# Seven of 48 weight splits given to GpSimd during attention, in a ViT block with a mixture of experts

### Which function is being tuned?

```python
def reference(x, ...):
    h = einsum('bnd,ed->bne', patches(x), W_proj) + b_proj + pos_emb      # 32 x 36 x 256, patch 768
    # attention: 16 heads of 16, causal, weights 1 + s + s*s/2
    n = layernorm(h)
    q, k, v = heads(n @ Wq.T) * 16 ** -0.5, heads(n @ Wk.T), heads(n @ Wv.T)
    s = q @ k.T
    a = where(causal, 1 + s + 0.5 * s * s, 0)
    h = h + (merge(a @ v / (sum(a) + 1e-6))) @ Wo.T
    # mixture of experts: E = 8, K = 2, hidden 704; shared expert, hidden 384
    n = layernorm(h)
    top_w, top_i = top_k(softmax(n @ gate_w.T), 2)
    y = 0
    for e in range(8):
        y = y + comb[:, e] * ((silu(n @ w1[e]) * (n @ w3[e])) @ w2[e])
    return h + y + (silu(n @ sw1) * (n @ sw3)) @ sw2
```

### What does the change do?

GpSimd splits chunks 10 to 16 in three passes (scale in place, copy to float16, subtract), from seven new stage buffers that lie where the patches were. SyncE loads them when the patch projection is done, between chunks 2 and 3. Thirteen chunks are left beside the shared tiles and 18 beside the first seven blocks. The stage buffers, the loads' places in the queue and the counts waited for follow from that; `w_lo` and `w_hi` count only the chunks that VectorE and ScalarE split.

```diff
--- before.py
+++ after.py
@@ -44,13 +44,14 @@
 POS = ((0, 1, 0), (1, 3, 1), (3, 6, 2), (6, 9, 4))
 CHUNKS = E * 6
 IN_ATTENTION = 10
-IN_SHARED = (0, 0, 2, 3, 3, 3, 3, 2, 2)
-IN_BLOCK = (2, 2, 3, 3, 3, 3, 2, 1, 1)
-STAGES = 16
+ON_POOL = range(IN_ATTENTION, IN_ATTENTION + 7)
+IN_SHARED = (0, 0, 1, 2, 2, 2, 2, 2, 2)
+IN_BLOCK = (2, 2, 3, 3, 3, 3, 2)
+STAGES = 23
 HP = PD // 2
-STAGE_OF = ((0, 1, 2) * 3 + (0,) + (3, 4, 5, 6, 7, 0, 1, 2) + (11, 12, 13, 14, 15) + (3, 4, 5, 6, 7, 0, 1, 2)
-            + (11, 12, 13, 14, 15) + 2 * (8, 9, 10, 0, 1, 2))
-LOADS_AT = ((39, 40), (41,), (), (42, 43, 44), (45, 46, 47))
+STAGE_OF = ((0, 1, 2) * 3 + (0,) + tuple(range(16, 23)) + (3, 4, 5, 6, 7, 11, 12) + (0, 1, 2) + (13, 14, 15)
+            + (3, 4, 5, 6, 7, 11, 12) + (0, 1, 2) + (8, 9, 10) + (0, 1, 2) + (8, 9))
+LOADS_AT = ((37, 38), (39, 40, 41), (42,), (43,), (44, 45), (46, 47))
 AHEAD = 4
 
 
@@ -95,6 +96,8 @@
         later = early[:, WEXP:2 * WEXP]
         gate_b = later[:, 0:2 * TILES * (BLOCKS + 1)].rearrange("p (j b) -> p j b", j=2 * TILES)
         rhs_b = later[:, 512:512 + PARTS * TILES * BLOCKS].bitcast(BF16).rearrange("p (j b v) -> p j b v", j=2 * TILES, v=PARTS)
+        TABLES = 1664 + TILES * P
+        mid = experts[:, 4 * 2 * WEXP:6 * 2 * WEXP].bitcast(F32)
         hot_p = later[:, 1664:1664 + TILES * P].bitcast(BF16).rearrange("p (j q) -> p j q", j=2 * TILES)
         shared_w = sb("shared_w", [P, SW])
         xa = sb("xa", [P, DC * GPAD])
@@ -193,7 +196,7 @@
                   "pool_step ident_s consts fw_hi fw_lo h_mm h_res st ag sd rs xh x_tr x_hi x_lo "
                   "qk_mm qk_ev v_mm v_ev s_mm sq a_rdy o_mm o_raw o_turn o_r o_n oT_mm oT_s pad_z probs_z "
                   "op_mm op_res st2 ag2 sd2 rs2 xh2_s x2_tr x2_f lg_mm rt ex_s pre_mm sel_s ramp_s hot_s table_mm row_s x2_out blk_s "
-                  "shared_in g_mm g_act g_mul y_mm y_add x2_hi x2_lo x_t0 x_t1 h_t0 h_t1 h_t2 bg0 bg1 ba0 ba1 bm0 bm1 "
+                  "shared_in g_mm g_act g_mul y_mm y_add x2_hi x2_lo x_t0 x_t1 h_t0 h_t1 h_t2 pw_scaled pw_hi pw_lo bg0 bg1 ba0 ba1 bm0 bm1 "
                   "bh_hi bh_lo last_tr last_hi last_lo by_mm by_ev acc_init acc_add pb_add").split():
             s(n)
 
@@ -221,8 +224,12 @@
         stages = [stage[:, 0], stage[:, 1], stage_third] + [
             early[:, i * STAGE:(i + 1) * STAGE] for i in range(5)] + [
             shared_w[:, i * STAGE:(i + 1) * STAGE] for i in range(3)] + [
-            later[:, i * STAGE:(i + 1) * STAGE] for i in range(5)]
-        assert 5 * STAGE <= WEXP and len(stages) == STAGES and len(STAGE_OF) == CHUNKS
+            later[:, i:i + STAGE] for i in (TABLES, TABLES + STAGE, 0, STAGE, 2 * STAGE)] + [
+            mid[:, i * STAGE:(i + 1) * STAGE] for i in range(5)] + [
+            mid[:, 2 * WEXP - (i + 1) * STAGE:2 * WEXP - i * STAGE] for i in range(2)]
+        assert 3 * STAGE <= TABLES and TABLES + 2 * STAGE <= WEXP and WEXP + TILES * D <= 2 * WEXP - 2 * STAGE
+        assert 5 * STAGE <= WEXP and TILES * PD <= 2 * WEXP - 2 * STAGE
+        assert len(stages) == STAGES and len(STAGE_OF) == CHUNKS
 
         def stage_of(i):
             return STAGE_OF[i]
@@ -239,9 +246,13 @@
         def expert_at(e, half, off, size):
             return experts[:, bass.ds(e * (2 * WEXP) + (half * WEXP + off), size)]
 
+        def in_order(n):
+            return n - len([i for i in ON_POOL if i < n])
+
         def load_chunk(sp, i):
             if before(i):
-                sp.wait_ge(s("w_lo"), before(i)[-1] + 1)
+                assert before(i)[-1] not in ON_POOL
+                sp.wait_ge(s("w_lo"), in_order(before(i)[-1]) + 1)
             for rows, k, lo, hi, src in expert_chunk(i)[2]:
                 sp.dma_start(staged(i)[rows, lo:hi].rearrange("p (k n) -> p k n", k=k),
                              src).then_inc(s(f"stage_in{stage_of(i)}"), 16)
@@ -249,27 +260,29 @@
         def chunk_hi(act, i):
             off, size, _ = expert_chunk(i)
             act.wait_ge(s(f"stage_in{stage_of(i)}"), arrived(i))
+            if i == 4 * 6:
+                act.wait_ge(s("pw_lo"), len(ON_POOL))
             if i == 6 * 6:
-                act.wait_ge(s("w_lo"), 28)
+                act.wait_ge(s("w_lo"), in_order(35))
             if i == 7 * 6:
-                act.wait_ge(s("w_lo"), 36)
+                act.wait_ge(s("w_lo"), in_order(37))
             nc.scalar.activation(expert_at(i // 6, 0, off, size), staged(i)[:, 0:size], ACT.Copy,
                                  scale=WS).then_inc(s("w_hi"), 1)
 
         def chunk_lo(dve, i):
             off, size, _ = expert_chunk(i)
-            dve.wait_ge(s("w_hi"), i + 1)
+            dve.wait_ge(s("w_hi"), in_order(i) + 1)
             nc.vector.scalar_tensor_tensor(expert_at(i // 6, 1, off, size), staged(i)[:, 0:size], WS,
                                            expert_at(i // 6, 0, off, size), ALU.mult, ALU.subtract).then_inc(s("w_lo"), 1)
 
         def beside_tile(T):
-            first = IN_ATTENTION + sum(IN_SHARED[:T])
+            first = ON_POOL[-1] + 1 + sum(IN_SHARED[:T])
             return range(first, first + IN_SHARED[T])
 
         def beside_block(b):
             first = CHUNKS - sum(IN_BLOCK[b:])
             return range(first, first + IN_BLOCK[b])
-        assert IN_ATTENTION + sum(IN_SHARED) + sum(IN_BLOCK) == CHUNKS
+        assert IN_ATTENTION + len(ON_POOL) + sum(IN_SHARED) + sum(IN_BLOCK) == CHUNKS
 
         def tokens(T):
             return slice(T * P, (T + 1) * P)
@@ -290,7 +303,12 @@
                 for i, (lo, hi, after) in enumerate(POS):
                     if after == T:
                         sp.dma_start(hres[:, lo:hi, :], pos_rows[:, lo:hi, :]).then_inc(s(f"pos_in{i}"), 16)
-            for i in range(IN_ATTENTION):
+            for i in range(3):
+                load_chunk(sp, i)
+            sp.wait_ge(s("h_mm"), TILES)
+            for i in range(IN_ATTENTION, IN_ATTENTION + 7):
+                load_chunk(sp, i)
+            for i in range(3, IN_ATTENTION):
                 load_chunk(sp, i)
             for i, w in enumerate((sw1, sw3)):
                 sp.dma_start(shared_w[:, i * DC * SHID:(i + 1) * DC * SHID].rearrange("p (k n) -> p k n", k=DC),
@@ -303,15 +321,17 @@
                 sp.wait_ge(s(f"x_in{b % AHEAD}"), 16 * (b // AHEAD) + 16)
                 sp.dma_start_transpose(xT[:, b % 2], xblk[:, b % AHEAD, :]).then_inc(s(f"x_t{b % 2}"), 16)
 
-            for i in range(10, 36):
-                if i == 10:
+            for i in range(IN_ATTENTION + 7, 37):
+                if i == 17:
                     sp.wait_ge(s("o_mm"), GROUPS)
-                elif i == 17:
+                elif i == 22:
+                    sp.wait_ge(s("oT_mm"), GROUPS)
+                elif i == 26:
                     sp.wait_ge(s("x2_out"), 16 * TILES)
                     sp.wait_ge(s("x2_f"), TILES)
-                elif i == 18:
+                elif i == 27:
                     sp.wait_ge(s("table_mm"), 1)
-                elif i == 26:
+                elif i == 30:
                     turn_x(0)
                     turn_x(1)
                 load_chunk(sp, i)
@@ -322,8 +342,6 @@
                     sp.wait_ge(s("by_mm"), b - 2)
                 sp.dma_start_transpose(hlT[:, b % 3], hl[:, b % 2, :]).then_inc(s(f"h_t{b % 3}"), 16)
             sp.wait_ge(s("y_mm"), TILES)
-            for i in range(36, 39):
-                load_chunk(sp, i)
             for b in range(BLOCKS - 1):
                 if b + 2 < BLOCKS:
                     turn_x(b + 2)
@@ -413,6 +431,17 @@
             step(nc.gpsimd.memset(xh2[:, 0, :], 0.0))
             pool.dma_start(acc[TOK:TOK + P, :], xh2[:, 0, :]).then_inc(s("zero_done"), 16)
             pool.dma_start(x2d[TOK:TOK + P, :], xh2[:, 0, :].bitcast(F16)).then_inc(s("zero_done"), 16)
+
+            for n, i in enumerate(ON_POOL):
+                off, size, _ = expert_chunk(i)
+                pool.wait_ge(s(f"stage_in{stage_of(i)}"), arrived(i))
+                nc.gpsimd.tensor_scalar(staged(i)[:, 0:size], staged(i)[:, 0:size], WS, None,
+                                        ALU.mult).then_inc(s("pw_scaled"), 1)
+                pool.wait_ge(s("pw_scaled"), n + 1)
+                nc.gpsimd.tensor_copy(expert_at(i // 6, 0, off, size), staged(i)[:, 0:size]).then_inc(s("pw_hi"), 1)
+                pool.wait_ge(s("pw_hi"), n + 1)
+                nc.gpsimd.tensor_tensor(expert_at(i // 6, 1, off, size), staged(i)[:, 0:size],
+                                        expert_at(i // 6, 0, off, size), ALU.subtract).then_inc(s("pw_lo"), 1)
 
             for T in range(TILES):
                 pool.wait_ge(s("x2_hi"), T + 1)
@@ -1108,7 +1137,9 @@
             def up(b):
                 e = expert_of(b)
                 if b < E:
-                    pe.wait_ge(s("w_lo"), 6 * b + 4)
+                    pe.wait_ge(s("w_lo"), in_order(6 * b + 4))
+                if b == 2:
+                    pe.wait_ge(s("pw_lo"), len(ON_POOL))
```

(2 more changed lines are left out.)

### What does the profiler show before the change?

The page is one execution under the profiler, slowest core; times in us unless marked ns, Lnnn a source line. Parts: engine busy times, 40 slices in busy tenths (PEclk is TensorE's granted clock), DMA queues, the critical chain, the costliest instruction groups (busy, mean ns, idle before and its releaser), DMA issues.

```text
span 316.3 us, 7140 instructions
## 1 busy us (share of the span) xinstructions
PE 280.8 (89%) x2462; PEld 215.7 (68%) x2462; DVE 196.0 (62%) x439; ACT 138.9 (44%) x274; POOL 103.0 (33%) x165
## 2 busy tenths in 40 slices
PE   3879969999978997799998997999999999999950
PEld 2658857778756886699965675677676676766740
DVE  0287768988967768968888878444434344443330
ACT  0114279898843660046666656333232232232210
POOL 3791000000002730062411565354453543623131
PEclk9999999999979997979999999999999999999995
DMA  6991003315105720099999999989888898987631
GB/s 196 404 380 37 2 3 97 98 50 175 67 2 159 272 93 13 0 310 294 351 331 228 175 242 251 158 141 133 127 132 140 128 147 104 154 126 114 93 35 17
DMA packets 69185, 47.28 MB, mean 149 GB/s; under 512 B 50816, under 2 KB 61824, under 8 KB 69024
## 3 DMA queue, kind: packets, MB, share of 16 engines
q1 hardware_dynamic: 62672, 35.79, 46.6%
q0 software_dynamic: 5760, 9.18, 17.0%
q10 hardware_dynamic: 720, 1.84, 1.7%
HBM read 28.98 MB, written 5.90 MB: 110 GB/s over the span
## 4 chain that ended last, share of the span: by engine, by line
PE 74%; DVE 12%; ACT 5%; DMA 4%; issue 3%; POOLq 1%; SPq 0%; ACTq 0%; DVEq 0%
PE bank L893 15%; PE bank L895 14%; PE bank L894 14%; PE bank L907 6%; PE bank L1037 5%; PE bank L1085 3%; PE bank L968 3%; PE bank L953 2%; DMA experts<-in_patches 2%; PE bank L977 2%; PE bank L1013 2%; PE bank L1137 2%; PE bank L1136 2%; DMA fw<-xh 1%; ACT experts L498 1%
## 5 line engine op out<-in xcount | busy, mean ns | idle before, releaser
L893 PE MATMUL bank<-experts,fw 128*128 x200 | 62.6, 313 | 3.5 <-DVE experts L262 2.2
L451 POOL DMA_INDIRECT out<-fw,row_of x25 | 40.8, 1631 | 74.4 <-DVE fw L854 52.6
L895 PE MATMUL bank<-experts,fw 128*128 (+1 forms) x201 | 62.8, 312 | 0.0
L894 PE MATMUL bank<-experts,fw 128*128 x200 | 62.5, 313 | 0.0
L846 DVE SCALAR_TENSOR_TENSOR fw<-bank,fw 128x352 f32<-128x352 f32 x50 | 26.1, 524 | 50.1 <-ACT fw L557 50.0
L557 ACT ACTIVATE fw<-bank 128x352 f32<-128x352 f32 x50 | 23.2, 464 | 70.0 <-PE bank L895 69.9
L424 POOL DMA_INDIRECT xh<-x2d,row_of x25 | 28.9, 1157 | 38.6 <-DVE row_of L796 21.2
L893 PE MATMUL bank<-experts,xa 128*128 x126 | 34.4, 273 | 1.7 <-DVE xa L877 1.7
L894 PE MATMUL bank<-experts,xa 128*128 x126 | 34.3, 273 | 0.0
L895 PE MATMUL bank<-experts,xa 128*128 x125 | 34.1, 273 | 0.0
L907 PE MATMUL bank<-experts 128*128 128x256 f32 x108 | 28.2, 415 | 5.6 <-DMA experts<-in_patches 5.6
(11 more groups left out here) (181 smaller groups left out, 525.5 us busy)
## 6 DMA issues: line engine op xcount, KB each, us to landing
experts<-in_L_ffn_w SPq DMA_DIRECT2D x14, 352.0 KB, 5.6
stage<-in_L_ffn_w SPq DMA_DIRECT2D x9, 352.0 KB, 3.7
experts<-in_patches SPq DMA_DIRECT2D x7, 384.0 KB, 8.8
shared_w<-in_L_ffn_w SPq DMA_DIRECT2D x6, 352.0 KB, 4.9
stage<-in_L_ffn_w SPq DMA_DIRECT2D x5, 384.0 KB, 5.1
shared_w<-in_L_ffn_sw SPq DMA_DIRECT2D x3, 384.0 KB, 5.0
experts<-in_L_ffn_w SPq DMA_DIRECT2D x3, 384.0 KB, 6.8
x2d<-experts POOLq DMA_DIRECT2D x9, 128.0 KB, 3.5
```

Source lines behind the costliest of these rows:

```text
L451: pool.indirect_dma_start(acc, bass.IndirectOffsetOnAxis(row_of[:, b - 2:b - 1], 0), ysb[:, b % 2, :], None, compute_op=ALU.add).then_inc( ...
L893: t.matmul(psum, stat(0), lo, start=first, stop=False)
L894: t.matmul(psum, stat(0), hi, start=False, stop=False)
L895: return t.matmul(psum, stat(1), hi, start=False, stop=last)
```

### How long did it take before?

| | us |
|---|---|
| three runs | 317.29, 318.35, 319.60 (median 318.35) |
| profiled execution, its own time | 318.0 |
| its span in the trace | 316.3 |
| busy: PE / DVE / ACT / POOL | 280.8 / 196.0 / 138.9 / 103.0 |
| stages: patches / attention / routing / shared expert / blocks | to about 40 / 94 / 134 / 159 / the end |

### What did the forecast say?

TensorE was taken as nearly always busy from about 134 us; 318.35 - 3.5 (vanished waits) + 5.2 (new wait for chunk 46) = 320.0 us, 8 times in 10 between 316.5 and 325.0, with attention the open part.

### Did it help?

The edit cost 4.0% of the run time.

The changed kernel takes 331.6 us (330.33 to 331.81) against 318.98 us (317.29 to 319.76): ratio 1.0395, 95% interval 1.035 to 1.0441. It is 12.6 us slower, outside the forecast range of 316.5 to 325. A time here is the median of all executions of a kernel, while a ratio and its interval come from the executions in the faster state alone, so the two need not divide out exactly.

The account below looks back on a forecast made before the run.

Parts of the forecast that it names:

- the sorting of VectorE's instructions in attention: Attention: masks and splits classed with products reading two operands, not stretched beside GpSimd; two PSUM evictions per group might be.
- the second kind: Attention: VectorE instructions reading two operands, such as products, which did not stretch behind a 2.97 us GpSimd fill.
- The forecast's fear: Attention: two PSUM evictions per group might stretch beside GpSimd, as a VectorE tensor_scalar on SBUF did to 2.75 us.
- the bad case: Attention: if PSUM evictions are held, six groups lose about 0.7 us each and the time is near 324.
- GpSimd's time: Attention: GpSimd's 21 passes take 27 us in all, estimated from 1.8 us for a 768-column pass, which fits.
- The late chunk: Ahead of block 7: chunk 46, loaded after block 5's turn, there at about 199.2; 5.2 us of new TensorE wait.
- What should be won: Between 134 and 215 us: TensorE's waits for a transposed token block and a last split vanish, 3.5 us.
- the 2.2 us for the last split: Up-projection of block 7: TensorE's wait for its last split vanishes, as the split moves from block 6 to block 5.
- The wait for the transposed tokens: Between 134 and 215 us: this 1.3 us wait vanishes, as three chunk loads no longer stand ahead of the transpose.
- fewer splits beside the shared tiles free almost nothing: From about 134 us: TensorE is nearly always busy, so moving seven of 48 splits off VectorE and ScalarE frees little.

### Why was the prediction wrong?

**The main cause: GpSimd's passes held VectorE in attention, 9.65 of 12.6 us.** The VectorE instructions held were the mask, which follows the square of the scores, and the low halves of the weight splits. With the passes cut to 8 columns and every load and buffer of the change kept, the mask is back from 850 to 600 ns, the first output projection back from 101.5 to 91.5 us, and the kernel at 323.2 us instead of 331.6. With chunk 46 loaded one block earlier in both, full passes gave 329.3 us and passes of 8 columns 319.6: 9.7 us apart. A VectorE instruction with both operands in SBUF that meets a GpSimd pass over SBUF waits for the end of that pass: a mask of 601 ns ended 1.92 us after its start, 0.46 us behind a subtraction of 2.04 us. Shorter passes cost less: a copy of 1.1 us in place of the subtraction gave 325.2 us, the subtraction in four pieces 325.5 us, with attention 5.6 and 5.5 us shorter. TensorE's clock is no rival there: in the changed kernel it was at 0.50 from about 59 to 62 us, but with only the load of chunk 46 moved it stayed at 1.00, and the groups of attention around that place took 6.3 us each in both, instead of 4.7.

The Trainium skill, SBUF — State Buffer, section Who interferes with whom, states this: "A DVE instruction with two SBUF inputs contends with a GpSimd instruction that reads SBUF", and calls the contention an exclusive lock. The traces agree, in the mask that ends 0.46 us behind the pass, and in the copy with one input, which holds it as the subtraction does.

**The step that failed** was the sorting of VectorE's instructions in attention. The forecast read from the trace of before that a tensor_scalar on SBUF waited 2.75 us behind a GpSimd fill, while products reading two operands did not, put masks and splits with the second kind, and so counted nothing for them. But the product it read, at 18.25 us in the kernel before (0.42 us), ended before the fill began at 19.54; it ran beside a GpSimd addition of 1.8 us, beside whose twin a tensor_scalar on SBUF took 1.11 us instead of 0.41:

```profile
15.85 3.63 POOL L377 TENSOR_TENSOR hres<-hres,ob 128x768 f32<-128x768 f32 x2
...
16.69 1.11 DVE L609 TENSOR_SCALAR ob<-hres,mv,rstd 128x256 f32<-128x256 f32 x1
```

And such products read one of their operands from PSUM; the masks and splits read both from SBUF. The row had been read for its number of operands, not for where they lie: `hres<-bank,hres` against `experts<-experts,amask`. The forecast's fear went to the wrong instructions too: it held the PSUM evictions for the endangered ones, and beside GpSimd's passes these kept 0.41 and 0.37 us. Its price for the bad case, near 324 us, was 0.7 us for each of six groups; the masks alone took 11.0 us more.

**GpSimd's time.** 27 us were forecast for the 21 passes; from 41 to 79 us GpSimd was busy nearly without a break, about 37 us, since it too was slowed and the scaling in place is recorded at 2.4 us a pass. That it fits into attention was right, and no help: each microsecond there stood beside a busy VectorE.

**The late chunk was right as a mechanism and too large in size.** The forecast had chunk 46 land after the turn of block 5, ScalarE wait for it with block 6's silu behind, and TensorE wait 5.2 us ahead of block 7 (its terms add up to 0.2 us more). ScalarE waited 3.86 us and TensorE 2.84. The turn took 1.63 us to issue, where 2.89 were taken from before, and the chunk landed in 4.2 us and not 5.4. With the load one block earlier that wait went and the time was 329.3 us, the intervals of the two ratios overlapping; with that edit beside the 8-column passes the kernel is at 1.0005 of before (0.996 to 1.0049). So the two causes, GpSimd's passes and this load, account for the slowdown; the second cost more than its wait in the traces where the clock fell after it, as with the 8-column passes (a wait of 3.7 us and 2.6 us of slower matmuls).

**What should be won was there, but small.** Of the 3.5 us of waits that should vanish, the 2.2 us for the last split went. The wait for the transposed tokens only shrank, from 1.3 to 1.0 us. New waits of 1.2 and 0.5 us ahead of blocks 4 and 5 were not forecast; the trace names no releaser for them, and nothing was run on them. The forecast that fewer splits beside the shared tiles free almost nothing held: from the first output projection to the first expert matmul it is 67.0 us before and after.

### What carries over to other kernels?

Before giving work to GpSimd, list what VectorE runs in that stretch and look where each operand lies: instructions with two SBUF operands, and tensor_scalar from SBUF to SBUF, waited for the end of a GpSimd pass, those that read PSUM kept their time here. An engine that looks idle is not free if it takes turns with the stage's bottleneck. If such work must run there, cut it into short instructions, which costs less but not nothing (1.0146 of before with quarters, against 1.0395), and keep a load whose landing an in-order engine waits for away from the path to the next block.

### What did the runs show of the hardware?

- The exclusion works in both directions: a quarter subtraction of 192 columns took about 0.9 us in alternation with masks of 0.6 us, which took about 0.9 as well; beside VectorE instructions that read PSUM quarters of 176 columns took 0.52.
- The record of GpSimd's scaling in place (2.2 to 2.8 us) is longer than what it holds: a mask that began in its later part kept 0.60 us, as at 48.42 us in the changed kernel beside a record from 46.58 to 49.06.
- After 3.68 us without a matmul (8-column passes) TensorE's granted clock fell to 0.50 (1.2 GHz) and the float16 matmuls of 352 columns took 0.50 us instead of 0.31, so that block 7 took 2.6 us more. The length of one wait did not settle whether it fell: it also fell after 3.84 us (the copy), 2.04 us (the quarters) and 2.51 us (attention of the changed kernel), and stayed at 1.00 after 2.84 us (block 7 of the changed kernel), 2.56 us (8-column passes with the early load) and 2.52 us (attention with the early load alone, at the same place as the 2.51).
